# Cross-attention with routed FFN: project the values before the keys, with dummy matmuls ahead of the first load

## The chip, the cores and the metric

One NeuronCore of a Trainium2 chip runs the whole kernel. The metric is the device time of one execution in microseconds; it was 625.73 us before the change (median of three runs, 624.64 to 626.73).

## The reference

`x` is 8 batches of 128 rows by 512 columns and `ctx` has the same shape. In short:

```python
xn = layernorm(x)
q, k, v = xn @ Wq, ctx @ Wk, ctx @ Wv     # 32 query heads, 8 key and value heads, D = 128
q, k = rope(q, pos), rope(k, pos)         # q * cos + rotate_half(q) * sin
attn = softmax(where(mask == 0, -1e9, q @ k.T / sqrt(D)))
x = x + (attn @ v) @ Wo
h = layernorm(x)
w = top8(softmax(h @ router.T + router_bias))
x = x + h * sum(w) + w @ expert_bias
```

## The kernel before, in words

Five engines run five lists of instructions, written out by hand and held together by semaphores; nothing reorders them. SP issues nearly all loads, ACT (ScalarE) and DVE (VectorE) read PSUM, POOL (GpSimd) works in SBUF, and PE (TensorE) does all products.

Every float32 product is made of three matmuls: each operand is split into a rounded part `hi` (ACT copies it to float32r) and a rest `lo` (DVE or POOL subtracts), and PE adds hi·hi, hi·lo and lo·hi in one PSUM bank (`pair`, L904, and `three`, L910). A contraction over 512 columns has C = 4 chunks, so one output tile of 128 by 512, here called a unit, is 12 matmuls.

The work before the attention steps is 16 key units (8 heads, two halves of 512 tokens), 16 value units (two halves of the columns, 8 batches) and the first 7 query units. Units are counted by `u`; `proj_done` counts those that PE has finished and `proj_free` those whose bank has been read. Key units and the first value units walk through four banks (`proj0`, `proj1`, `outp0`, `outp1`), value and query units through two.

A key or query unit is then rotated, one unit after the other, over three engines: ACT copies it from PSUM with its halves swapped into one of two `rot` buffers (`swap_halves`, L462 and L463), POOL multiplies that by the sine (`rotate`, L343), DVE multiplies the bank by the cosine (`times_cos`, L645, which frees the bank) and adds the two (`add_rotated`, L651). The third engine's add frees the `rot` buffer for the unit after the next. A value unit only needs one DVE copy (`copy_values`, L686).

Weights pass through two rings in SBUF: `ring_a` (two slots: key and query weights) and `ring_b` (four slots: value and output weights). The semaphores `a_hi`, `a_lo`, `b_hi` and `b_lo` count the splits; a ring slot is loaded anew when its `lo` is done.

Two more things have to be transposed on PE on the way. The rotary table is gathered by eight indirect DMAs that POOL issues (L362) and is transposed in two halves (`transpose_table`, L916) behind the second and third key unit. The normalised `x` goes through two `x_norm` buffers and the banks `probT` and `attnT`: DVE normalises (L692), PE transposes (L963), ACT makes `xT_hi` (L473), DVE makes `xT_lo` (`lo_x`, L698). This is threaded through the value units, from the one numbered X_AFTER = 5 on.

Before the change the order is keys, values, queries. PE then computes the first scores (L984) once four queries are rotated.

Of the kernel before, what the change touches and what calls it, by code (L numbers as in the profile page):

```python
# [19 lines left out]
F32 = mybir.dt.float32  # L20
# [18 lines left out]
P = 128  # L39
# [13 lines left out]
U_K = 0  # L53
U_V = U_K + KV * NH
U_Q = U_V + KB * B
X_AFTER = 5
# [3 lines left out]
KEYS = [(0, 0), (1, 0), (0, 1), (1, 1)] + [(g, half) for g in range(2, KV) for half in range(NH)]  # L60
# [9 lines left out]
def xattn_ffn(nc, x, ctx, pos, mask, rope, wq, wk, wv, wo, router, router_bias, expert_bias, out):  # L70
    with ExitStack() as stack:
# [22 lines left out]
        table = at("table", [B, 2 * D], F32, 90)  # L94
        mask_in = at("mask_in", [B, S], I32, 98)
# [13 lines left out]
        wq_hi = at("wq_hi", [GH, C, D], F32R, 122)  # L109
        wq_lo = at("wq_lo", [GH, C, D], F32R, 130)  # L110

        wk_hi = at("wk_hi", [WK, C, D], F32R, 138)
        wk_lo = at("wk_lo", [WK, C, D], F32R, 146)
        qT = at("qT", [2, GH, W], F32, 138)
# [15 lines left out]
        x_norm = at("x_norm", [2, E], F32, 198)  # L130
# [34 lines left out]
        key_banks = proj + outp  # L165
# [17 lines left out]
        dma_out = [sem("dma_out0"), sem("dma_out1")]  # L183
        ident_done = sem("ident_done")
# [66 lines left out]
        def projection_bank(u):  # L251
            return key_banks[u % len(key_banks)] if u < U_V else proj[u % 2]
# [16 lines left out]
        def _(sp):  # L269
# [15 lines left out]
            for half in range(NH):  # L285
                sp.dma_start(ring_a[:, half, :], wk[half]).then_inc(dma_a[half], 16)
                for c in range(C):
                    cols = slice(half * W, (half + 1) * W)
                    sp.dma_start(ctx_in[:, c, cols], ctx[c * P:(c + 1) * P, cols]).then_inc(dma_ctx[half * C + c], 16)
            for r in range(RA, KV):  # L290
                sp.wait_ge(a_lo, r - RA + 1)
                sp.dma_start(ring_a[:, r % RA, :], wk[r]).then_inc(dma_a[r % RA], 16)
                if r == RA + 1:
                    sp.wait_ge(dma_table[B - 1], 16)
                    for half in range(NH):
                        rows = slice(half * HB, (half + 1) * HB)
                        sp.dma_start(resid[:, rows, :], x[rows].rearrange("b s e -> s b e")).then_inc(dma_x[half], 16)
                if r == RA + 2:
                    sp.dma_start(mask_in[:, :, :], mask).then_inc(dma_mask, 16)
                    sp.dma_start(routerT[:, :, :], router).then_inc(dma_router, 16)  # L300
                    sp.dma_start(ebias[:, :], expert_bias).then_inc(dma_ffn, 16)
                    sp.dma_start(rbias[:, :], router_bias.unsqueeze(0)).then_inc(dma_ffn, 16)
                if r == RA + 3:
                    for i in range(RB):
                        load_wv(i)
            for i in range(RB, KB * C):
                sp.wait_ge(b_lo, i - RB + 1)
                load_wv(i)
            load_wq(0, 0)
            load_wq(0, 1)  # L310
            for h in range(GH):
                load_wo(0, h)
# [25 lines left out]
        def _(pool):  # L338
# [22 lines left out]
            for b in range(B):  # L361
                pool.indirect_dma_start(table[:, b, :], None, rope,  # L362
                                        bass.IndirectOffsetOnAxis(ap=pos_idx[:, b:b + 1], axis=0),
                                        bounds_check=MAX_POS - 1).then_inc(dma_table[b], 16)
            for k, (g, half) in enumerate(KEYS):
                if g == 0:
                    pool.wait_ge(table_done, 2 * (half + 1))
                rotate((k, 0, 0), half)
                if k % NH == NH - 1:
                    i = k // NH  # L370
                    if i + 2 < KV:
                        lo_a(wk_lo[:, (i + 2) % WK], wk_hi[:, (i + 2) % WK], i % RA, i + 3)
                    if 3 <= i < 3 + C:
                        lo_b(wv_lo[0][:, i - 3, :], wv_hi[0][:, i - 3, :], (i - 3) % RB, i - 2)

            pool.wait_ge(power_done, 1)
            pool.wait_ge(var_done, 1)
            pool.tensor_tensor(x_rstd[:, :], x_var[:, :], power[:, :], ALU.pow).then_inc(rstd_done, 1)
            for i in range(C, 2 * C):
                lo_b(wv_lo[1][:, i - C, :], wv_hi[1][:, i - C, :], i % RB, i + 1)  # L380
            for h in range(GH):
                lo_a(wq_lo[:, h], wq_hi[:, h], h % RA, A_Q + h + 1)
# [71 lines left out]
        def _(act):  # L454
# [30 lines left out]

            for half in range(NH):
                wait_ring(act, dma_a, half, RA)
                hi_a(wk_hi[:, half], half)
                for c in range(C):
                    cols = slice(half * W, (half + 1) * W)  # L490
                    act.wait_ge(dma_ctx[half * C + c], 16)
                    act.activation(ctxT_hi[:, c, cols], ctx_in[:, c, cols], ACT.Copy).then_inc(ctx_hi, 1)
            for k in range(KV * NH):
                swap_halves((U_K + k, 0, 0), k)
                if 1 <= k <= NH:
                    copy_table(k - 1)
                if k % NH == NH - 1:
                    i = k // NH
                    if i + 2 < KV:

                        wait_ring(act, dma_a, i + 2, RA)
                        hi_a(wk_hi[:, (i + 2) % WK], i % RA)
                    if 3 <= i < 3 + C:
                        wait_ring(act, dma_b, i - 3, RB)
                        hi_b(wv_hi[0][:, i - 3, :], (i - 3) % RB)

            for i in range(C, 2 * C):

                wait_ring(act, dma_b, i, RB)
                hi_b(wv_hi[1][:, i - C, :], i % RB)  # L510
            for b in range(B - GH):
                hi_x(b)

            act.wait_ge(proj_done, U_V + B)
            for h in range(GH):
                wait_ring(act, dma_a, A_Q + h, RA)
                hi_a(wq_hi[:, h], h % RA)
                hi_x(B - GH + h)
# [123 lines left out]
        def _(dve):  # L642
# [10 lines left out]

            dve.wait_ge(dma_pos, 16)
# [6 lines left out]
            for half in range(NH):  # L661
                dve.wait_ge(a_hi, half + 1)
                dve.tensor_tensor(wk_lo[:, half], chunks(ring_a[:, half, :]), wk_hi[:, half].bitcast(F32), ALU.subtract).then_inc(a_lo, 1)
                for c in range(C):
                    cols = slice(half * W, (half + 1) * W)
                    dve.wait_ge(ctx_hi, half * C + c + 1)
                    dve.tensor_tensor(ctxT_lo[:, c, cols], ctx_in[:, c, cols], ctxT_hi[:, c, cols].bitcast(F32),
                                      ALU.subtract).then_inc(ctx_lo, 1)
            for k, (g, half) in enumerate(KEYS):
                dst = kT[:, g, half * W:(half + 1) * W]  # L670
                if g == 0:
                    dve.wait_ge(table_done, 2 * (half + 1))
                times_cos(U_K + k, k, 0, 0, dst, half)
                add_rotated(U_K + k, k, 0, 0, dst)
                if k % NH == NH - 1:
                    b = k // NH
                    if b % HB == 0:
                        dve.wait_ge(dma_x[b // HB], 16)
                    dve.bn_stats(x_stats[:, b, :], resid[:, b, :]).then_inc(x_counted, 1)
                if k == KV:  # L680
                    dve.wait_ge(dma_mask, 16)
                    dve.tensor_scalar(mask_bias[:, :, :], mask_in[:, :, :], 0.0, MASKED, ALU.is_equal, ALU.mult).then_inc(mask_done, 1)
            def copy_values(i):
                half, b = i // B, i % B
                dve.wait_ge(proj_done, U_V + i + 1)
                dve.tensor_copy(values[:, b, half * W:(half + 1) * W], proj[i % 2][:, :]).then_inc(proj_free, 1)  # L686
# [13 lines left out]

            for i in range(KB * B):
                copy_values(i)
                if i == 0:
# [5 lines left out]
                if i == X_AFTER - 2:  # L709
                    dve.wait_ge(rope_done, KV * NH)  # L710
                    dve.wait_ge(rstd_done, 1)
                if 0 <= i - X_AFTER + 2 < B:
                    normalise_x(i - X_AFTER + 2)
                if 0 <= i - X_AFTER - 1 < B:
                    lo_x(i - X_AFTER - 1)
# [187 lines left out]
        def _(pe):  # L903
# [22 lines left out]

            for k, (g, half) in enumerate(KEYS):
                u = U_K + k
                if g < 2 or half == 0:
                    pe.wait_ge(a_lo, g + 1)  # L930
                if k >= len(key_banks):
                    pe.wait_ge(proj_free, u - len(key_banks) + 1)
                cols = slice(half * W, (half + 1) * W)
                for c in range(C):
                    if g == 0:
                        pe.wait_ge(ctx_lo, half * C + c + 1)
# [208 lines left out]
```

## Time and profile before

| what | value |
|---|---|
| timed runs, median | 625.73 us |
| span of the profiled execution (first to last instruction) | 623.1 us |
| PE busy | 606.7 us, 97% of the span |
| DVE / ACT / POOL busy | 422.2 / 345.9 / 331.5 us |
| first matmul starts | 5.86 us after the span's start |
| first query matmul starts | 103.93 us |
| first score matmul starts | 120.22 us |

The profile records one execution, and of that execution it gives the span alone; the median of the timed runs stands 2.6 us above this span, which is what lies around the instructions. Times inside the kernel are counted from the span's start. A matmul's row lasts longer than the distance to the next one, because matmuls are pipelined; the distance between starts is what a matmul costs.

### The profile page before, as it was taken

The page shows a single profiled execution, that of the slowest core. Times are in us where ns is not written, and L with a number is a line of the kernel's source. Part 1 is how long each engine was busy: PE and PEld are TensorE (multiplying, and loading weights), DVE is VectorE, ACT ScalarE, POOL GpSimd, SP SyncE. Part 2 cuts the span into 40 slices and gives each one's busy share as a digit, 9 for nine tenths or more (in the row PEclk, how much of TensorE's full clock was granted, in tenths as well). Part 3 has the DMA queues.
Part 4 walks back from the last instruction along what each step waited for, and adds up shares of the span by engine and source line. Part 5 has one row for each costly group of instructions (what it writes and reads, how often), then busy time and mean ns, then how long its engine had stood idle before and what let it go on. Part 6 is the DMA issues. An engine that isn't in the chain of part 4 may idle for free.

```text
span 623.1 us, 10377 instructions
## 1 busy us (share of the span) xinstructions
PE 606.7 (97%) x3066; PEld 503.9 (81%) x3066; DVE 422.2 (68%) x712; ACT 345.9 (56%) x1006; POOL 331.5 (53%) x319
## 2 busy tenths in 40 slices
PE   6999999899999999999999999999999999999997
PEld 4787888688888888888888888888888888887774
DVE  4788453777667766776677667666766776669984
ACT  6555031576557655655665565557555755575543
POOL 5798421765338533853484347435643664364432
PEclk9999999999999999999999999999999999999997
DMA  7632210202003100310031003000300120000001
GB/s 253 247 110 83 68 41 28 68 18 52 1 1 102 35 1 1 101 34 0 0 101 34 0 0 115 20 0 12 106 17 0 34 67 0 0 2 2 34 36 66
DMA packets 15947, 29.41 MB, mean 47 GB/s; under 512 B 1906, under 2 KB 2290, under 8 KB 15922
## 3 DMA queue, kind: packets, MB, share of 16 engines
q1 hardware_dynamic: 15394, 28.06, 14.7%
q0 software_dynamic: 384, 1.05, 0.5%
q8 instruction: 12, 0.20, 0.1%
q14 instruction: 13, 0.11, 0.1%
q10 hardware_dynamic: 144, 0.00, 0.0%
HBM read 27.01 MB, written 2.10 MB: 47 GB/s over the span
## 4 chain that ended last, share of the span: by engine, by line
PE 86%; POOL 6%; DVE 3%; issue 2%; ACT 1%; DMA 1%; POOLq 0%; ACTq 0%; DVEq 0%
PE proj L906 11%; PE proj L908 11%; PE proj L907 11%; PE outp L1027 9%; PE outp L1029 9%; PE outp L1028 9%; PE score L984 9%; PE probT L997 4%; POOL rot L343 3%; PE attnT L906 2%; PE attnT L908 2%; PE attnT L907 2%; POOL wo_lo L352 1%; PE proj L1060 1%; POOL table L362 1%
## 5 line engine op out<-in xcount | busy, mean ns | idle before, releaser
L525 ACT ACTIVATE probs<-score,negmax 128x128 f32<-128x128 f32 x256 | 90.3, 365 | 61.3 <-DVE negmax L737 61.2
L343 POOL TENSOR_TENSOR rot<-rot,sinT 128x512 f32<-128x512 f32 x80 | 108.1, 1353 | 19.3 <-ACT rot L463 16.1
L462 ACT ACTIVATE rot<-proj 64x512 f32<-64x512 f32 x72 | 42.7, 594 | 130.0 <-PE proj L908 126.7
L729 DVE SCALAR_TENSOR_TENSOR score<-score,mask_bias 128x512 f32<-128x512 f32 x64 | 44.7, 698 | 97.8 <-PE score L984 97.8
L386 POOL TENSOR_TENSOR probs<-probs,rsum 128x512 f32<-128x512 f32 x64 | 66.6, 1040 | 83.0 <-DVE rsum L743 83.0
L1027 PE MATMUL outp<-wo_hi,oT_hi 128*128 128x512 f32 x256 | 107.0, 418 | 0.9 <-DVE oT_lo L772 0.9
L1029 PE MATMUL outp<-wo_hi,oT_lo 128*128 128x512 f32 x256 | 100.7, 393 | 0.0
L906 PE MATMUL proj<-xT_hi,wq_hi 128*128 128x512 f32 x256 | 100.0, 391 | 0.0
L1028 PE MATMUL outp<-wo_lo,oT_hi 128*128 128x512 f32 x256 | 99.9, 390 | 0.0
L908 PE MATMUL proj<-xT_hi,wq_lo 128*128 128x512 f32 x256 | 99.7, 389 | 0.0
L907 PE MATMUL proj<-xT_lo,wq_hi 128*128 128x512 f32 x256 | 99.6, 389 | 0.0
L651 DVE TENSOR_TENSOR qT<-qT,rot 128x512 f32<-128x512 f32 x64 | 76.9, 1201 | 26.6 <-POOL rot L343 26.6
L394 POOL TENSOR_TENSOR v_lo<-values,v_hi 128x128 fp32r<-128x128 f32 x64 | 30.3, 474 | 120.1 <-ACT v_hi L532 120.1
L984 PEld LDWEIGHTS score<-kT,qT 128*128 128x128 f32 x512 | 66.5, 191 | 9.7 <-issue 4.2
L984 PE MATMUL score<-kT,qT 128*128 (+1 forms) x512 | 67.9, 275 | 2.4 <-DVE qT L651 2.3
L1029 PEld LDWEIGHTS outp<-wo_hi,oT_lo 128*128 128x128 f32 x256 | 48.0, 188 | 11.4
L906 PEld LDWEIGHTS proj<-xT_hi,wq_hi 128*128 128x128 f32 x256 | 48.1, 188 | 10.4 <-issue 0.5
L908 PEld LDWEIGHTS proj<-xT_hi,wq_lo 128*128 128x128 f32 x256 | 48.0, 188 | 10.1
L1027 PEld LDWEIGHTS outp<-wo_hi,oT_hi 128*128 128x128 f32 x256 | 48.2, 188 | 9.9 <-DVE oT_lo L772 2.2
L907 PEld LDWEIGHTS proj<-xT_lo,wq_hi 128*128 128x128 f32 x256 | 48.1, 188 | 9.9
L1028 PEld LDWEIGHTS outp<-wo_lo,oT_hi 128*128 128x128 f32 x256 | 48.4, 189 | 8.3
L348 POOL TENSOR_TENSOR wq_lo<-ring_a,wq_hi 128x512 fp32r<-128x512 f32 x32 | 41.8, 1306 | 20.7 <-ACT wq_hi L466 20.7
(130 smaller groups left out, 1169.0 us busy)
## 6 DMA issues: line engine op xcount, KB each, us to landing
ring_a<-in_wq SPq DMA_DIRECT2D x32, 256.0 KB, 2.7
ring_b<-in_wo SPq DMA_DIRECT2D x32, 256.0 KB, 2.9
ring_a<-in_wk SPq DMA_DIRECT2D x8, 256.0 KB, 3.6
ctx_in<-in_ctx SPq DMA_DIRECT2D x8, 256.0 KB, 5.2
resid<-in_x SPq DMA_DIRECT2D x2, 1024.0 KB, 6.5
ring_b<-in_wv SPq DMA_DIRECT2D x8, 256.0 KB, 3.8
out<-ff_out SPq DMA_DIRECT2D x7, 256.0 KB, 2.0
mask_in<-in_mask SPq DMA_DIRECT2D x1, 512.0 KB, 7.9
```

The source lines that it names most:

```text
L343: pool.tensor_tensor(rot[:, k0 % 2, :], rot[:, k0 % 2, :], sinT[:, half * W:(half + 1) * W], ALU.mult).then_inc(sin_done, 1)
L386: pool.tensor_tensor(probs[:, p], probs[:, p], rsum[:, p, :].unsqueeze(2).broadcast_to([P, GH, S]), ALU.mult).then_inc(soft_done, 1)
L525: last = act.activation(probs[:, p, h, :], heads(score[p][:, :])[:, h, :], ACT.Exp, bias=negmax[:, p, h:h + 1], accum_out=sums[:, p, h:h + 1])
L651: dve.tensor_tensor(dst, dst, rot[:, k % 2, :], ALU.add).then_inc(rope_done, 1)
L729: dve.scalar_tensor_tensor(heads(score[p][:, :]), heads(score[p][:, :]), SCALE, mask_bias[:, b, :].unsqueeze(1).broadcast_to([P, GH, S]), ...
L906: pe.matmul(ps, s_hi, m_hi, start=start, stop=False)
L907: pe.matmul(ps, s_hi, m_lo, start=False, stop=False)
L908: return pe.matmul(ps, s_lo, m_hi, start=False, stop=stop)
L984: last = pe.matmul(score[p][:, h * S:(h + 1) * S], qT[:, half % 2, h, b % HB * S:(b % HB + 1) * S], kT[:, b0 // B + g, b * S:(b + 1) * S], ...
L1027: pe.matmul(outp[b % 2][:, :], oT_hi[:, cols], w[0], start=h == 0, stop=False)
L1028: pe.matmul(outp[b % 2][:, :], oT_hi[:, cols], w[1], start=False, stop=False)
L1029: pe.matmul(outp[b % 2][:, :], oT_lo[:, cols], w[0], start=False, stop=h == GH - 1).then_inc(o_done, 1)
```

## The change

Values now come first, then keys, then queries; all units before the queries walk through the four banks, and U_V is 0, U_K is 16.

* Ten dummy matmuls of 128 columns (WARM) on a zeroed `rot` run on PE before anything else.
* SP loads the first half of `ctx` and the first half of the value weights in turns, chunk by chunk. PE computes the first four value units together: for each chunk four hi·hi matmuls, one per bank, then four with `ctxT_lo`, then four with `wv_lo`.
* The table is transposed behind value units 5 and 7, and `x` behind the units 10 to 17, of which 16 and 17 are the first two key units.
* The first four key weights are split by POOL before the keys begin; in the key stage POOL splits one more key or query weight per pair of key units, and the value weights no longer fall in that stage.
* `x_norm` moves to the memory of `ring_b`, the table and the mask move to memory of `kT`, and key and query weights trade places.

The core of the diff (after the change DVE's L645, L651 and L698 are L659, L665 and L705, and PE's L963 is L984):

```diff
-U_K = 0
-U_V = U_K + KV * NH
-U_Q = U_V + KB * B
-X_AFTER = 5
-KEYS = [(0, 0), (1, 0), (0, 1), (1, 1)] + [(g, half) for g in range(2, KV) for half in range(NH)]
+U_V = 0
+U_K = U_V + KB * B
+U_Q = U_K + KV * NH
+TABLE_AFTER = 5, 7
+X_AFTER = 10
+WARM = 10
+KEYS = [(g, half) for g in range(KV) for half in range(NH)]
...
# SP
+            for c in range(C):
+                load_ctx(0, c)
+                load_wv(c)
+            for c in range(C):
+                load_ctx(1, c)
+            load_x(0)
+            for i in range(RB, KB * C):
+                sp.wait_ge(b_lo, i - RB + 1)
+                load_wv(i)
+            load_x(1)
+            for r in range(RA):
+                sp.dma_start(ring_a[:, r, :], wk[r]).then_inc(dma_a[r], 16)
...
# POOL, behind the eight table gathers
+            pool.wait_ge(b_lo, C)
+            for i in range(C, 2 * C):
+                lo_b(wv_lo[1][:, i - C, :], wv_hi[1][:, i - C, :], i % RB, i + 1)
+            pool.wait_ge(power_done, 1)
+            pool.wait_ge(var_done, 1)
+            pool.tensor_tensor(x_rstd[:, :], x_var[:, :], power[:, :], ALU.pow).then_inc(rstd_done, 1)
+            for r in range(WK):
+                lo_a(wk_lo[:, r], wk_hi[:, r], r % RA, r + 1)
...
# DVE
+            dve.memset(rot[:, 0, :], 0.0).then_inc(warm_done, 1)
...
+            def x_stage(u):
+                if 0 <= u - X_AFTER + 2 < B:
+                    normalise_x(u - X_AFTER + 2)
+                if 0 <= u - X_AFTER - 1 < B:
+                    lo_x(u - X_AFTER - 1)
...
                 times_cos(U_K + k, k, 0, 0, dst, half)
                 add_rotated(U_K + k, k, 0, 0, dst)
+                x_stage(U_K + k)
...
# PE
+            pe.wait_ge(warm_done, 1)
+            for i in range(WARM):
+                pe.matmul(attnT[:, 0:P], rot[:, 0, 0:P], rot[:, 0, 0:P], start=True, stop=True)
+            early = range(len(early_banks))
+            for c in range(C):
+                pe.wait_ge(ctx_hi, c + 1)
+                pe.wait_ge(b_hi, c + 1)
+                for b in early:
+                    pe.matmul(projection_bank(U_V + b)[:, :], ctxT_hi[:, c, b * S:(b + 1) * S], wv_hi[0][:, c, :],
+                              start=c == 0, stop=False)
+                pe.wait_ge(ctx_lo, c + 1)
...
+                pe.wait_ge(b_lo, c + 1)
...
+            def transpose_x(b):
+                pe.wait_ge(norm_done, b + 1)
...
+                if b >= 2:
+                    pe.wait_ge(x_lo, b - 1)
...
             for k, (g, half) in enumerate(KEYS):
...
+                pe.wait_ge(proj_free, u - len(early_banks) + 1)
...
+                if 0 <= u - X_AFTER < B:
+                    transpose_x(u - X_AFTER)
```

**PE at the program's start.** Before, the first rows are key matmuls, each chunk waiting for its `ctxT_lo`:

```order
L906 MATMUL proj<-ctxT_hi,wk_hi 128x512 [waits ctx_lo,a_lo]
L907 MATMUL proj<-ctxT_lo,wk_hi 128x512
L908 MATMUL proj<-ctxT_hi,wk_lo 128x512
L906 MATMUL proj<-ctxT_hi,wk_hi 128x512 [waits ctx_lo]
L907 MATMUL proj<-ctxT_lo,wk_hi 128x512
```

After, the same place on PE:

```order
L956 MATMUL attnT<-rot 128x128 [waits warm_done]
L956 MATMUL attnT<-rot 128x128 x9
L964 MATMUL proj<-wv_hi,ctxT_hi 128x512 [waits b_hi,ctx_hi]
L964 MATMUL proj<-wv_hi,ctxT_hi 128x512
L964 MATMUL outp<-wv_hi,ctxT_hi 128x512 x2
L968 MATMUL proj<-wv_hi,ctxT_lo 128x512 [waits ctx_lo]
L968 MATMUL proj<-wv_hi,ctxT_lo 128x512
L968 MATMUL outp<-wv_hi,ctxT_lo 128x512 x2
L972 MATMUL proj<-wv_lo,ctxT_hi 128x512 [waits b_lo]
```

The dummies stand ahead of the first wait for a load, and each wait now guards four matmuls that are ready without the `lo` parts.

**DVE where x is split (`xT_lo`).** Before, each split stands behind a copy of values, which waits for PE alone:

```order
L686 COPY values<-proj 128x512 [waits proj_done]
L692 TENSOR_SCALAR x_norm<-resid,x_mv,x_rstd 128x512 [waits x_ps]
L698 TENSOR_TENSOR xT_lo<-probT,xT_hi 128x4x128 [waits x_hi]
L686 COPY values<-proj 128x512 [waits proj_done]
L692 TENSOR_SCALAR x_norm<-resid,x_mv,x_rstd 128x512 [waits x_ps]
L698 TENSOR_TENSOR xT_lo<-attnT,xT_hi 128x4x128 [waits x_hi]
```

After, at the last value unit and the first two key units:

```order
L693 COPY values<-outp 128x512 [waits proj_done]
L699 TENSOR_SCALAR x_norm<-resid,x_mv,x_rstd 128x512 [waits x_ps]
L705 TENSOR_TENSOR xT_lo<-probT,xT_hi 128x4x128 [waits x_hi]
L659 TENSOR_TENSOR kT<-proj,cosT 128x512 [waits rot_done,table_done,mask_done]
L665 TENSOR_TENSOR kT<-kT,rot 128x512 [waits proj_free,sin_done]
L705 TENSOR_TENSOR xT_lo<-attnT,xT_hi 128x4x128 [waits x_hi]
L659 TENSOR_TENSOR kT<-proj,cosT 128x512 [waits rot_done,table_done]
```

Three of the eight splits (b = 5, 6, 7) now stand behind the rotation of a key, which waits for ACT and POOL.

**PE behind the second key unit**, after the change; the rows ahead are the end of that unit, the rows behind the start of the third:

```order
L934 MATMUL proj<-ctxT_lo,wk_hi 128x512
L935 MATMUL proj<-ctxT_hi,wk_lo 128x512
L984 MATMUL attnT<-ident,x_norm 128x128 [waits x_lo,norm_done]
L984 MATMUL attnT<-ident,x_norm 128x128 x3
L933 MATMUL outp<-ctxT_hi,wk_hi 128x512 [waits proj_free,a_lo]
```

The last transpose of `x` (b = 7) asks for six splits, so for the one of b = 5, the third-last row of the DVE fence above (`xT_lo<-attnT`), and the third key unit stands behind it.

## Rows read from the trace of the kernel before

**Rows 1.** The page's head: span, then busy time and instructions of the engines.
```profile
span 623.1 us, 10377 instructions
PE 606.7 (97%) x3066; PEld 503.9 (81%) x3066; DVE 422.2 (68%) x712; ACT 345.9 (56%) x1006; POOL 331.5 (53%) x319
```

**Rows 2.** Stretch, length, busy PE, PEld, DVE, ACT, POOL (count), granted clock, DMA, GB/s.
```profile
5.86:103.93 98.07, 96.55 (x433) 77.78 (x433) 62.27 (x89) 41.23 (x70) 59.12 (x43) 1.00 0.36 119
```

**Rows 3.** Timeline of PE, start: us, duration, instruction, [idle before <-releaser].
```profile
5.86 0.77 PE L906 MATMUL proj<-ctxT_hi,wk_hi 128*128 128x512 f32 x1 [5.86 <-DVE ctxT_lo L667]
...
9.99 0.63 PE L908 MATMUL proj<-ctxT_hi,wk_lo 128*128 128x512 f32 x1
...
11.22 0.39 PE L906 MATMUL proj<-ctxT_hi,wk_hi 128*128 128x512 f32 x1
```

**Rows 4.** Timeline of PE: two waits in the key stage.
```profile
18.67 0.63 PE L922 MATMUL probT<-ident,table 128*128 128x128 f32 x4 [0.74 <-DMA table<-in_rope,pos_idx]
...
50.33 0.50 PE L906 MATMUL outp<-ctxT_hi,wk_hi 128*128 128x512 f32 x1 [0.38 <-POOL wk_lo L348]
```

**Rows 5.** Timeline of PE: two neighbouring transposes of x among the value units.
```profile
72.86 0.60 PE L963 MATMUL probT<-ident,x_norm 128*128 128x128 f32 x4
...
76.06 0.60 PE L963 MATMUL attnT<-ident,x_norm 128*128 128x128 f32 x4
```

**Rows 6.** Timeline of all engines: first queries, up to the first scores.
```profile
103.93 0.39 PE L906 MATMUL proj<-xT_hi,wq_hi 128*128 128x512 f32 x1
104.13 0.69 DVE L686 COPY values<-proj 128x512 f32<-128x512 f32 x1 [2.03 <-PE proj L908]
...
106.65 0.39 PE L906 MATMUL proj<-xT_hi,wq_hi 128*128 128x512 f32 x1
...
106.90 0.59 ACT L462 ACTIVATE rot<-proj 64x512 f32<-64x512 f32 x1 [10.38 <-PE proj L908]
...
108.17 1.29 POOL L343 TENSOR_TENSOR rot<-rot,sinT 128x512 f32<-128x512 f32 x1 [12.96 <-ACT rot L463]
...
109.42 1.29 POOL L352 TENSOR_TENSOR wo_lo<-ring_b,wo_hi 128x512 fp32r<-128x512 f32 x1
109.50 1.77 DVE L651 TENSOR_TENSOR qT<-qT,rot 128x512 f32<-128x512 f32 x1 [0.68 <-POOL rot L343]
...
120.22 1.13 PE L984 MATMUL score<-kT,qT 128*128 128x128 f32 x8 [2.26 <-DVE qT L651]
121.11 0.48 PE L906 MATMUL proj<-xT_hi,wq_hi 128*128 128x512 f32 x1
```

**Rows 7.** Timeline of DVE, POOL and ACT: key rotations.
```profile
29.69 0.69 DVE L651 TENSOR_TENSOR kT<-kT,rot 128x512 f32<-128x512 f32 x1
...
34.95 1.53 POOL L343 TENSOR_TENSOR rot<-rot,sinT 128x512 f32<-128x512 f32 x1 [0.46 <-ACT rot L463]
...
36.51 1.77 DVE L651 TENSOR_TENSOR kT<-kT,rot 128x512 f32<-128x512 f32 x1 [0.59 <-POOL rot L343]
...
39.11 0.59 ACT L462 ACTIVATE rot<-proj 64x512 f32<-64x512 f32 x1 [1.52 <-PE proj L908]
...
55.13 0.59 ACT L462 ACTIVATE rot<-outp 64x512 f32<-64x512 f32 x1 [2.35 <-DVE kT L651]
```

**Rows 8.** Timeline of POOL and ACT: start, and ACT's waits for loads.
```profile
0.74 0.20 POOL L354 MEMSET ident<- 128x128 f32 x1 [0.29 <-POOLq L1140]
...
3.69 0.63 ACT L466 ACTIVATE wk_hi<-ring_a 128x512 fp32r<-128x512 f32 x1 [1.03 <-DMA ring_a<-in_wk]
4.36 0.63 ACT L492 ACTIVATE ctxT_hi<-ctx_in 128x512 fp32r<-128x512 f32 x1
...
6.29 1.23 ACT L492 ACTIVATE ctxT_hi<-ctx_in 128x512 fp32r<-128x512 f32 x2 [1.30 <-DMA ctx_in<-in_ctx]
...
11.63 0.63 ACT L492 ACTIVATE ctxT_hi<-ctx_in 128x512 fp32r<-128x512 f32 x1 [0.42 <-DMA ctx_in<-in_ctx]
```

**Rows 9.** Timeline of POOL: the reciprocal root of the variance of x.
```profile
62.70 1.68 POOL L378 TENSOR_TENSOR x_rstd<-x_var,power 128x8 f32<-128x8 f32 x1 [2.82 <-DVE x_var L708]
```

More of the change, by code:

```diff
@@ L292, in _ @@
                 sp.dma_start(ring_a[:, r % RA, :], wk[r]).then_inc(dma_a[r % RA], 16)
[L293 to L308, printed above, removed]
             load_wq(0, 0)
             load_wq(0, 1)
+            sp.wait_ge(x_ps, B)
             for h in range(GH):
@@ L368, in _ @@
                 rotate((k, 0, 0), half)
[L369 to L382, printed above, removed]
+                if half == NH - 1 and g + WK < KV:
+                    r = g + WK
+                    lo_a(wk_lo[:, r % WK], wk_hi[:, r % WK], r % RA, r + 1)
+                elif half == NH - 1:
+                    h = g + WK - KV
+                    lo_a(wq_lo[:, h], wq_hi[:, h], h % RA, A_Q + h + 1)
             def soften(p, count):
@@ L507, in _, with hi_ctx @@
[L507 to L518, printed above, removed]
+            def hi_ctx(half, c):
+                cols = slice(half * W, (half + 1) * W)
+                act.wait_ge(dma_ctx[half * C + c], 16)
+                act.activation(ctxT_hi[:, c, cols], ctx_in[:, c, cols], ACT.Copy).then_inc(ctx_hi, 1)
@@ new lines, in hi_wv, with hi_wk @@
+            def hi_wv(i):
+                wait_ring(act, dma_b, i, RB)
+                hi_b(wv_hi[i // C][:, i % C, :], i % RB)
+            def hi_wk(r):
+                wait_ring(act, dma_a, r, RA)
+                hi_a(wk_hi[:, r % WK], r % RA)
+            for c in range(C):
+                hi_ctx(0, c)
+                hi_wv(c)
+            for c in range(C):
+                hi_ctx(1, c)
+            for i in range(C, 2 * C):
+                hi_wv(i)
+            for half in range(NH):
+                copy_table(half)
@@ new lines, in _ @@
+            act.wait_ge(proj_done, U_V + B)
+            for r in range(RA):
+                hi_wk(r)
+            for b in range(U_K - X_AFTER):
+                hi_x(b)
+                if b < RA:
+                    hi_wk(RA + b)
+            for k, (g, half) in enumerate(KEYS):
+                swap_halves((U_K + k, 0, 0), k)
+                if U_K + k - X_AFTER < B:
+                    hi_x(U_K + k - X_AFTER)
+                if half == NH - 1 and g + WK < KV:
+                    hi_wk(g + WK)
+                elif half == NH - 1:
+                    h = g + WK - KV
+                    wait_ring(act, dma_a, A_Q + h, RA)
+                    hi_a(wq_hi[:, h], h % RA)
@@ L927, in _ @@
             for k, (g, half) in enumerate(KEYS):
                 u = U_K + k
[L929 removed]
+                if half == 0:
                     pe.wait_ge(a_lo, g + 1)
[L931 to L932 removed]
+                pe.wait_ge(proj_free, u - len(early_banks) + 1)
                 cols = slice(half * W, (half + 1) * W)
[L934 to L938 removed]
```

171 lines of the change are left out of this document (84 added, 87 removed).

## The prediction

> **What bounds the kernel now.** I read four views in this order. The page's head shows a kernel bound by PE: 606.7 of 623.1 us busy, the next engine at 68% [rows 1]. So a change can only give back what PE loses by waiting or by running slowly, and the change touches only what stands ahead of the first scores. The busy time by stretch shows how little that is: from the first key matmul to the last value matmul PE is busy 96.55 of 98.07 us [rows 2]. The granted clock reads 1.00 there, but the timeline of PE's start shows the lower level: the 12 matmuls from 5.86 to 11.22 take 5.36 us, and the row at 9.99 lasts 0.63 us where the one at 11.22 lasts 0.39 [rows 3]. One query unit of 12 matmuls takes 106.65 - 103.93 = 2.72 us at the full 2.4 GHz, 0.227 us each [rows 6], so half of those 5.36 us, **2.64 us**, is lost to the 1.2 GHz level and to waits for `ctx` chunks. The timelines of the later stages give the waits.
>
> **What PE must do, and what it loses.** Up to the first query matmul there are 384 matmuls of 0.227 = 87.2 us. Eight transposes of x cost 3.20 (72.86 to 76.06, with one unit between) - 2.72 = 0.48 each, 3.8 [rows 5]. The 16 table transposes cost about what eight 128-column matmuls cost twice, 2 x 0.89 (120.22 to 121.11) = 1.8 [rows 6]. Sum 92.8. The first query starts at 103.93, the first matmul at 5.86 [rows 3, 6]: 98.1 us, so **5.3 us are lost** on the way: 2.64 at the start; 0.90 waiting for the table (0.74 idle and 0.16 for the pipelined end of the matmul ahead, 0.39 - 0.227) and 0.54 for a key weight that POOL splits late (0.38 + 0.16) [rows 4]; 1.2 in smaller waits of that kind.
>
> **The change, part by part.**
>
> *Start.* DVE zeroes `rot` from about 0.74, when POOL does its first memset [rows 8]; 512 columns take between that row's 0.20 and a DVE pass's 0.69 [rows 6], so PE begins its dummies near 1.3. A float32 matmul is two passes on PE: four score matmuls of 128 columns and two batches of them stand as x8 within 0.89 us, 0.111 a pass [rows 6]; at the low clock 0.222. Ten dummies are 20 passes, 4.4 us, and end at about 5.8. The first `ctx` chunk and the next load had landed by 3.69 and 4.36 and cost ACT 0.63 each [rows 8], so both `hi` parts are there by 5.0: the dummies, not the loads, set the start, **5.8 against 5.86**. Bounds 5.0 (loads) and 6.2 (late memset). In the trace the clock rose before 11.22, about 5 us after the first matmul; counted from 1.3 that is near 6, so the first real matmuls run at full clock, give or take a few at 0.2 each.
>
> *Chunk by chunk.* Loads come about 0.8 us apart (6.29 to 11.63 for seven of them) [rows 8], a chunk needs two, 1.5 us, and gives PE 12 matmuls, 2.72 us. PE stays behind the loads. The four banks finish one pitch apart, and DVE's copy starts 0.43 after the last matmul of its tile and takes 0.69 (104.13 less 103.70, one pitch ahead of 103.93) [rows 6], so value unit 4 finds its bank 0.43 + 0.69 + 0.05 - 4 x 0.227 = 0.3 us late. **Cost 0.3.**
>
> *Table, value weights, x.* These become free: the last gather was in by 18.67 [rows 4], and value unit 5 ends near 5.8 + 10.9 + 0.3 + 5.4 = 22.4. The statistics stand on DVE behind value units 4 and 7. Unit 7 ends at 28.7; one copy, four statistics and the aggregates, some six passes of 0.69, the root on POOL at 1.68 [rows 9], and one normalise at 0.69 make 35.5, while PE asks for it after unit 10, near 37.8. Cover 2 us; a late `x` would cost what exceeds it. On SP `x`, then the key weights and the mask, queue behind the wait for the first four value splits (about 11 us), and are wanted from 20 us on.
>
> *Keys.* POOL loses the value splits of this stage and has four key weights ready beforehand, so the 0.54 goes. But one new wait comes. The last transpose of x, behind the second key unit, wants the split b = 5, which stands on DVE behind the first key's rotation. From the start of that key's last matmul: 0.48 until ACT starts (106.42, one pitch ahead of 106.65, to 106.90), 1.27 for ACT's two copies (to 108.17) [rows 6], 1.56 until DVE may add (34.95 to 36.51), 0.69 for the add with POOL idle (29.69) [rows 7], 0.69 for the split: 4.7. PE gets there after 0.23 + 0.48 + 2.72 = 3.4. **Cost 1.2**, between 1.0 and 2.3 (the add at 1.77 as in row 36.51). Behind it waits the third key unit, and with it all that follows.
>
> *First queries.* Keys now end where values ended, so the last key's rotation lies in front of the first query's. Before, POOL had been idle for 12.96 us when it took the first query's product at 108.17, 4.24 after the first query matmul [rows 6]. Now the last key's product (1.53) and one weight split (1.29) occupy it from 1.5 to 4.3: it is just free. DVE however adds that key until about 4.8 (1.77 from 3.0), and a product beside it takes POOL longer (1.53 against 1.29). POOL's pair of product and `wo` split, about 2.9, is longer than PE's 2.72, so what is late there stays late up to the scores. **Cost 0.5**, between 0 (POOL free in time) and 1.2 (DVE late by a whole add).
>
> **Sum.** First query: 5.8 + 92.8 + 0.3 + 1.2, and 0.1 for the clock, = 100.2 instead of 103.93, 3.7 earlier. First scores 3.7 - 0.5 = 3.2 earlier; everything behind them is the same program in the same order and moves as a whole. The span of the profiled execution would be 623.1 - 3.2 = 619.9, and with the 2.6 us around it **622.5 us**, 0.5% under the median of 625.73.
>
> **The rivals.**
>
> *A. The dummies do not bring the clock up, or not in time.* Then the low level lasts about 5 us into the real work, and half of it, 2.3, is lost: 624.8. For it: what lifts the clock was seen here with 512 columns only [rows 3], and the dummies are 128 wide and all zeros. Against: PE is as continuously busy with them. The Trainium skill, TensorE: Matmul & The Clock Gate, Part 4, says that PE transposes do not count as busy for the clock as other matmuls do; were it so for these narrow dummies, this rival would hold, though they are ordinary matmuls. Its Part 1 says that the number of slow matmuls at a start varies from run to run, 6, 11 or 14 in its own measurements; by that the 2.64 would be an estimate of 1.3 to 3.1. Chance 0.13. If the dummies are slower than I take them, or a few small waits add up to over 1.3, the outcome is the same; 0.06 for that.
>
> *B. The keys' rotation falls behind (slower).* The place is the ring of two `rot` buffers over ACT, POOL and DVE. From 39.11 to 55.13 five keys took 16.02, 3.20 each [rows 7], when POOL had a value split in each pair. If it stayed so for 16 keys, the last key would be 16 x 0.48 = 7.7 late, and so would the queries and the first scores: 630.2. It turns the sign from 2.72 + 3.2 / 16 = 2.92 per key on. For it: product, add and copies with their gaps (1.27 + 1.56 + 1.77 + 0.1) make 4.7 per round of two keys, against 5.44 that PE takes. Against: that still fits, and the value splits are gone. Chance 0.07.
>
> *C. The new waits are hidden.* No wait at the second key (1.2) and none at the queries (0.5): 620.8. For it: each rests on one order of a few operations with gaps of 0.3 to 1 us. Chance 0.17.
>
> My forecast keeps 0.57.
>
> **How the numbers follow.** A measurement of this kernel can tell about 0.3% (1.9 us) from no change. Forecast and C are faster by more: 0.74. A and its like lie within: 0.19. B is slower: 0.07. The range runs from C with a start 0.2 earlier, 620.6, to A with 0.4 for a late memset, 625.2; B lies outside it.
>
> **What would show it.** Right: 20 dummy passes from about 1.3, the first real matmul near 5.8 and rows of 0.39 us within the first few; no wait of PE for the table; a wait of about 1 us in front of the transposes behind the second key unit, released by DVE's `xT_lo`; first query near 100.2, first score near 117. Wrong: rows of 0.63 until 10 us (A), key rotations more than 2.9 apart with PE waiting for a bank (B), or a wait for `x_norm` behind value unit 10, which I hold to be covered.

## The result

The changed kernel took **623.59 us** (median of 5 runs, 622.48 to 624.01), the kernel before in the same job 626.14 (5 runs): ratio 0.9956, 95% interval 0.9937 to 0.9975. A second job, told below, gave 622.87 and 0.9950 (0.9936 to 0.9964). The forecast was 622.5, from 620.6 to 625.2.

### The profile page after: what moved, and what is told of

It is laid out like the page before. It is cut to its first block, busy times and chain, and to the rows that moved or that the text cites. A ratio compares the mean times of both kernels' runs of the same rounds, so it can differ in the third digit from the quotient of the medians.

```text
span 621.8 us, 10424 instructions
## 1 busy us (share of the span) xinstructions
PE 609.8 (98%) x3086; PEld 508.5 (82%) x3086; DVE 422.3 (68%) x715; ACT 346.6 (56%) x1006; POOL 325.9 (52%) x317
## 4 chain that ended last, share of the span: by engine, by line
PE 91%; POOL 4%; DVE 2%; issue 1%; ACT 1%; DMA 1%; SPq 0%; ACTq 0%; DVEq 0%; POOLq 0%
PE proj L933 11%; PE proj L935 10%; PE proj L934 10%; PE outp L1077 9%; PE outp L1079 9%; PE outp L1078 9%; PE score L1034 9%; PE probT L1047 4%; PE attnT L933 2%; PE attnT L935 2%; PE attnT L934 2%; PE outp L935 2%; PE outp L933 2%; PE outp L934 2%; POOL rot L350 2%; POOL wo_lo L359 1%
## 5 line engine op out<-in xcount | busy, mean ns | idle before, releaser
L665 DVE TENSOR_TENSOR qT<-qT,rot 128x512 f32<-128x512 f32 x64 | 76.9, 1201 | 26.6 <-POOL rot L350 26.5
L539 ACT ACTIVATION_READ_ACCUMULATOR probs<-score,negmax 128x1 f32 x256 | 52.0, 203 | 0.0
```

Source lines behind the costliest of these rows:

```text
L539: last = act.activation(probs[:, p, h, :], heads(score[p][:, :])[:, h, :], ACT.Exp, bias=negmax[:, p, h:h + 1], accum_out=sums[:, p, h:h + 1])
L665: dve.tensor_tensor(dst, dst, rot[:, k % 2, :], ALU.add).then_inc(rope_done, 1)
```

## The profile after

The page's head of the changed kernel, with the rows that answer to [rows 1]: PE's busy time is higher than before, though the span is shorter: the dummies count as busy for 4.18 us.

```profile
span 621.8 us, 10424 instructions
PE 609.8 (98%) x3086; PEld 508.5 (82%) x3086; DVE 422.3 (68%) x715; ACT 346.6 (56%) x1006; POOL 325.9 (52%) x317
```

The timeline of the changed kernel, all engines, from the start to the first scores:

```profile
1.46 4.18 PE L956 MATMUL attnT<-rot 128*128 128x128 f32 x20 [1.46 <-DVE rot L668]
...
5.22 0.63 ACT L477 ACTIVATE wv_hi<-ring_b 128x512 fp32r<-128x512 f32 x1 [1.03 <-DMA ring_b<-in_wv]
...
5.99 0.70 PE L964 MATMUL proj<-wv_hi,ctxT_hi 128*128 128x512 f32 x2 [0.35 <-ACT wv_hi L477]
...
8.83 0.62 PE L964 MATMUL proj<-wv_hi,ctxT_hi 128*128 128x512 f32 x2
...
17.35 0.47 PE L933 MATMUL proj<-wv_hi,ctxT_hi 128*128 128x512 f32 x1 [0.20 <-DVE values L693]
...
22.92 1.04 PE L949 MATMUL score<-ident,table 128*128 128x128 f32 x8
...
38.31 0.60 PE L984 MATMUL probT<-ident,x_norm 128*128 128x128 f32 x4
...
60.40 0.69 DVE L665 TENSOR_TENSOR kT<-kT,rot 128x512 f32<-128x512 f32 x1 [0.64 <-POOL rot L350]
...
61.01 0.68 DVE L705 TENSOR_TENSOR xT_lo<-attnT,xT_hi 128x512 fp32r<-128x512 f32 x1
...
61.84 0.63 PE L984 MATMUL attnT<-ident,x_norm 128*128 128x128 f32 x4 [0.95 <-DVE xT_lo L705]
...
100.42 0.39 PE L933 MATMUL proj<-xT_hi,wq_hi 128*128 128x512 f32 x1
...
103.22 1.77 DVE L665 TENSOR_TENSOR kT<-kT,rot 128x512 f32<-128x512 f32 x1 [0.67 <-POOL rot L350]
...
104.67 1.48 POOL L350 TENSOR_TENSOR rot<-rot,sinT 128x512 f32<-128x512 f32 x1 [0.23 <-ACT rot L471]
...
115.02 1.74 DVE L665 TENSOR_TENSOR qT<-qT,rot 128x512 f32<-128x512 f32 x1 [0.57 <-POOL rot L350]
...
116.90 1.36 PE L1034 MATMUL score<-kT,qT 128*128 128x128 f32 x8 [2.25 <-DVE qT L665]
117.91 0.78 PE L933 MATMUL proj<-xT_hi,wq_hi 128*128 128x512 f32 x1
118.49 0.63 PE L934 MATMUL proj<-xT_lo,wq_hi 128*128 128x512 f32 x1
```

Down to the row at 116.90 this is close to what was forecast. The dummies run from 1.46, the twelve matmuls of the first chunk take 8.83 - 5.99 = 2.84 us, the full clock from the first of them on. The transposes of the table (22.92) and of `x` (38.31) stand without a wait. The wait behind the second key unit is there, 0.95 us, released by DVE's `xT_lo` behind the first key's add. The first query starts 3.51 us sooner than before, the first scores 3.32 [rows 6].

Then comes what the forecast did not have. The row at 118.49 lasts 0.63 us, as the slow ones of [rows 3] did. The busy time by stretch, with [rows 2]'s columns, shows the granted clock:

```profile
114.30:116.90 2.60, 0.35 (x2) 0.03 (x1) 2.03 (x3) 1.18 (x2) 2.60 (x3) 1.00 0.39 101
117.40:121.20 3.80, 3.80 (x14) 3.12 (x13) 1.99 (x3) 1.22 (x7) 0.49 (x1) 0.55 0.19 66
612.60:620.00 7.40, 6.03 (x14) 3.02 (x13) 2.95 (x11) 1.86 (x5) 2.52 (x2) 0.50 0.23 86
```

PE is all but idle ahead of the first scores (0.35 of 2.60 us), and behind them it runs for 3.8 us at a granted clock of 0.55, nearly all of it at 1.2 GHz. Of the 3.32 us that it led at the first scores, 1.71 are left at the first transpose of probabilities (126.75, before 128.46). The last row is the end of the kernel, where the clock is halved in every execution, before and after.

## The experiments

Two questions stood open: whether that fall of the clock belongs to the change, and whether the terms of the sum (dummies, the wait behind the second key, the chain to the first scores) are of the size that was forecast. Each diff is against the changed kernel unless it says otherwise. Jobs are the unit of comparison: kernels e1 to e4 shared one, e5 to e8 one, e9 to e11 one.

### e1: the kernel before, again

> The kernel before, unchanged, to see the granted clock of each of its executions. Theory G (the clock drops for a moment after the wait in front of the first scores, in most executions of either kernel, and costs about 1.6 us where it does): the timed executions show two levels, most of them near a mean clock of 0.990 and 626 us, few near 0.993 and 624.7 us. Theory N (only the changed kernel suffers that drop, and it is where its gain went): all executions near 0.993, the first scores at full clock.

Measured: 626.78 us (12 runs), ratio to itself 1.0005 (0.9992 to 1.0017). Its profiled execution had a span of 625.1 us, not the 623.1 of the profile ahead of the prediction. Its timeline of PE at the first scores:

```profile
120.02 1.45 PE L984 MATMUL score<-kT,qT 128*128 128x128 f32 x8 [2.26 <-DVE qT L651]
```

The busy time by stretch, ahead of and behind that row:

```profile
114.00:119.80 5.80, 3.76 (x16) 2.51 (x14) 4.64 (x6) 3.00 (x5) 5.80 (x5) 1.00 0.34 90
120.50:123.90 3.40, 3.40 (x13) 2.82 (x13) 1.99 (x3) 0.81 (x5) 0.50 (x1) 0.53 0.26 75
```

The same fall at the same place, in the kernel before. So it does not belong to the change; the execution that the prediction was made against happened to be without it. The timed executions agree with theory G: four took 625.13 to 625.36 us at a mean granted clock of 0.992 or 0.993, the other eight 626.47 to 627.84 us at 0.989 to 0.991. e5 shows the other side, the changed kernel without a fall.

### e5: the changed kernel, again

> The changed kernel, unchanged, beside the others on this chip, to see how its executions fall into two levels. If like is set against like (executions whose clock dropped behind the first scores against such, others against others), the change should be worth 3.0 to 3.4 us at either level, as at the first scores (116.9 against 120.0 to 120.2); the rival is that the level itself, more often the low one in the changed kernel, took part of the gain.

Measured: 622.87 us (6 runs), ratio 0.9950 (0.9936 to 0.9964), profiled span 620.8. Its wait ahead of the first scores is as long as the others:

```profile
117.24 1.13 PE L1034 MATMUL score<-kT,qT 128*128 128x128 f32 x8 [2.30 <-DVE qT L665]
```

Yet the stretch behind it has the full clock:

```profile
117.70:121.20 3.50, 3.50 (x21) 3.02 (x21) 1.99 (x3) 0.89 (x5) 0.52 (x1) 1.00 0.29 73
```

With four executions the two kernels can be compared like with like. "Fall" says whether the clock fell behind the first scores; the numbers are the starts of PE's rows in us:

| execution | fall | first query | first scores | first probabilities transposed | last such transpose | span |
|---|---|---|---|---|---|---|
| before | no | 103.93 | 120.22 | 128.46 | 598.84 | 623.1 |
| changed (e5) | no | 100.75 | 117.24 | 125.46 | 595.94 | 620.8 |
| before (e1) | yes | 103.72 | 120.02 | 129.83 | 600.34 | 625.1 |
| changed | yes | 100.42 | 116.90 | 126.75 | 597.14 | 621.8 |

Without the fall the change leads by 2.98, 3.00 and 2.90 us, with it by 3.12, 3.08 and 3.20; 3.0 to 3.4 was expected. The pairs are not alike in everything: e5 lost 0.55 us to slow matmuls at its start. A fall costs (126.75 - 116.90) - (125.46 - 117.24) = 1.63 us. The last 24 us add a little of either sign, since the halved clock at the kernel's end begins sooner in one execution than in another: 24.26 us from the last transpose to the end in the first row, 24.86 in the second, 24.76 and 24.66 in the others.

### e2: PE kept busy ahead of the first scores

```diff
                 if j == GH:
                     pe.wait_ge(table_done, 2 * NH)
+                    for _ in range(9):
+                        pe.matmul(attnT[:, :], xT_hi[:, 0, 0:P], xT_hi[:, 0, 0:W], start=True, stop=True)
```

> The changed kernel with nine idle matmuls (512 columns, 2.0 us, result never read) on PE in front of the first scores, where it waited 2.4 us. Theory G: the first scores start at 116.9 as before, no low clock behind them, span near 620.3, time about 622.0, 1.6 under the changed kernel. Theory N (the drop in the changed kernel's profiled execution is not due to that wait): the drop appears as often and the time stays at 623.6.

Measured: 622.53 us (5 runs), ratio 0.9942 (0.9927 to 0.9956); profiled span 619.5. The nine matmuls, whose results nothing reads, fill the wait. Timeline of PE in e2:

```profile
114.48 2.20 PE L1140 MATMUL attnT<-xT_hi 128*128 128x512 f32 x9
116.87 1.16 PE L1034 MATMUL score<-kT,qT 128*128 128x128 f32 x8 [0.19 <-DVE qT L665]
```

The busy time of the stretch behind, in e2:

```profile
117.40:121.20 3.80, 3.80 (x24) 3.30 (x23) 2.01 (x4) 1.17 (x7) 0.54 (x1) 1.00 0.23 69
```

The scores start when they did (116.87), the wait is 0.19 us instead of 2.25, and the clock stays at 1.00: 24 matmul rows begin in 3.8 us where the changed kernel had 14. One execution without a fall is no proof, as e5 had none either. But no profile with a shorter wait at this place shows a fall (e7 to e11 below), so PE's idle time is the likely condition of it, though not a sufficient one. Theory G's time of 622.0 was missed by 0.5 us. In the timed runs the gain is 0.3 to 1.1 us against the changed kernel's two medians, with intervals that overlap; as not every execution falls, it should be less than 1.63, and its size stays open.

### e4: without the dummies

```diff
-WARM = 10
+WARM = 0
```

> The changed kernel without its ten dummy matmuls. Theory 1 (the dummies are what brings the clock up early): the first real matmul stays near 6.0, since the loads set it, but matmuls run at the low level until about 10 to 11; first query and first scores about 2.2 us later, time about 625.8. Theory 2 (the clock comes up by itself as soon as chunks are computed without gaps, the dummies are idle ornament): time 623.6, unchanged.

Measured: 624.80 us (11 runs), ratio 0.9977 (0.9968 to 0.9986). Timeline of PE:

```profile
5.58 1.20 PE L964 MATMUL proj<-wv_hi,ctxT_hi 128*128 128x512 f32 x2 [5.58 <-ACT wv_hi L477]
...
8.28 1.06 PE L968 MATMUL outp<-wv_hi,ctxT_lo 128*128 128x512 f32 x2
...
9.93 0.63 PE L972 MATMUL outp<-wv_lo,ctxT_hi 128*128 128x512 f32 x2
10.40 0.63 PE L964 MATMUL proj<-wv_hi,ctxT_hi 128*128 128x512 f32 x2
```

A row of two matmuls lasts 1.06 us at 8.28 and 0.63 from 9.93 on, and the second chunk starts at 10.40 instead of 8.83: the dummies are worth **1.57 us**, and 1.61 at the first query (102.03 against 100.42). 2.2 was expected. The slow matmuls do cost about that, as the first chunk takes 10.40 - 5.58 = 4.82 us instead of 2.84, 1.98 more; but without the dummies it also begins 0.41 us sooner than in the changed kernel's profile.

### e6: the dummies in the kernel before

Against the kernel before: the memset of `rot` on DVE and the ten dummies ahead of PE's first key matmul, as in the change.

```diff
+            dve.memset(rot[:, 0, :], 0.0).then_inc(warm_done, 1)
...
+            pe.wait_ge(warm_done, 1)
+            for i in range(WARM):
+                pe.matmul(attnT[:, 0:P], rot[:, 0, 0:P], rot[:, 0, 0:P], start=True, stop=True)
```

> The kernel before with the ten dummy matmuls alone. Theory 1 (the dummies are worth what they are in the changed kernel, some 1.6 us): first scores near 118.5, time 624.7. Theory 2 (in the old order PE only reaches the next wait earlier: the chunks of ctx, then the table, whose last gather ends the wait near 18.5 whatever PE does): the wait for the table grows from 0.9 to about 2, first scores at 120.0, time unchanged within 0.4 us.

Measured: 626.56 us (12 runs), ratio 1.0008 (0.9997 to 1.0019): no gain. Timeline of PE:

```profile
12.26 0.39 PE L911 MATMUL proj<-ctxT_hi,wk_lo 128*128 128x512 f32 x1
14.67 1.06 PE L925 MATMUL score<-ident,table 128*128 128x128 f32 x8 [2.02 <-DMA table<-in_rope,pos_idx]
```

PE starts the last matmul ahead of the table's first half 1.45 us sooner than in the profile before (12.26 against 13.71; there the transposes began at 14.11 without a wait) and then waits 2.02 us for the gather. The second half, which there waited 0.74 [rows 4], waits no more and starts at 18.35 instead of 18.67; e1, without dummies, was there at 18.38. So in the old order the gather takes back what the dummies gave, as theory 2 had it. The first scores do come at 119.43, 0.59 us ahead of e1's, mainly as a wait of 0.70 for a key weight ahead of 50.10 in e1 has no counterpart here; whether that is the dummies' doing is not shown. Nor does it show in the time, but nine of the twelve timed executions had a mean clock of 0.990 or less, against six of seventeen of the kernel before, so more falls can hide a small gain. The order alone (e4) gives a ratio of 0.9977, the order and the dummies 0.995.

### e3: the split of x no longer behind the first key

In DVE's `x_stage` the split b = 5 is done behind the last value unit, ahead of the first key's rotation.

```diff
-                if 0 <= u - X_AFTER - 1 < B:
+                if 0 <= u - X_AFTER - 1 < B and u != U_K:
                     lo_x(u - X_AFTER - 1)
+                if u == U_K - 1:
+                    lo_x(u - X_AFTER)
```

> The changed kernel with one operation moved on DVE: the split of x for b = 5 stands behind the last value unit instead of behind the first key's rotation. Theory 1 (the wait of 1.1 us at the second key is on the path): that wait is gone, the first query and the first scores start about 1.1 us earlier (99.3 and 115.8), time about 622.5. Theory 2 (the keys' rotation would hold PE back anyway, so the wait only moves): first scores at 116.9 still, time 623.6.

Measured: 621.83 us (6 runs), ratio 0.9931 (0.9915 to 0.9946). The wait is gone: the transposes stand at 61.33 behind those at 58.11, 3.22 apart as in [rows 5]. The first query starts at 99.88, only 0.54 sooner than in the changed kernel (99.3 was expected), as in this execution some of the first matmuls were slow and the second chunk began at 9.42 instead of 8.83. From there to the first query it is 1.13 us less, so theory 1 held.

### e7 and e8: the output weights split later, alone and with e3's edit

In the chain to the first scores DVE's adds last 1.77 us where they begin beside a split of POOL, 0.69 where POOL is idle [rows 6, 7]. Here POOL splits the first output weight behind the fourth query's product, the other three behind the fifth (the expectation of e7 names another place):

```diff
                 rotate((KV * NH + j, 0, 0), j // GH % NH)
-                if j < GH:
-                    lo_b(wo_lo[:, j, :], wo_hi[:, j, :], j, KB * C + j + 1)
+                if j == GH - 1:
+                    lo_b(wo_lo[:, 0, :], wo_hi[:, 0, :], 0, KB * C + 1)
                 if j == GH:
+                    for h in range(1, GH):
+                        lo_b(wo_lo[:, h, :], wo_hi[:, h, :], h, KB * C + h + 1)
                     soften(0, 1)
```

> The changed kernel with POOL's four splits of output weights behind the third query's rotation instead of one behind each of the first four. Theory 1 (the first scores wait for POOL's chain of rotation and split, 2.9 us a query): the four rotations keep PE's pace of 2.7, the wait in front of the first scores shrinks from 2.4 to about 1 us or less, first scores near 115.2, no drop of the clock behind them, time about 620.5 to 621.5. Theory 2 (the splits are needed just as early and the wait moves to the first output products): first output products no earlier than now, time 623.5.

> The changed kernel with both edits, the split of x for b = 5 ahead of the first key and the output weights split late. If the two waits are independent: first query near 99.3, first scores near 114.1, time about 619.5; if the second edit only uncovers what the first one gained: as the better of the two alone.

Measured: e7 622.56 us (6 runs), ratio 0.9941 (0.9928 to 0.9954); e8 621.11 (6 runs), 0.9918 (0.9904 to 0.9932). Timeline of e8, all engines:

```profile
7.37 0.63 ACT L499 ACTIVATE ctxT_hi<-ctx_in 128x512 fp32r<-128x512 f32 x1 [2.65 <-DMA ctx_in<-in_ctx]
...
8.80 0.70 PE L968 MATMUL proj<-wv_hi,ctxT_hi 128*128 128x512 f32 x2 [0.27 <-issue]
...
110.42 0.69 DVE L667 TENSOR_TENSOR qT<-qT,rot 128x512 f32<-128x512 f32 x1 [0.68 <-POOL rot L350]
...
113.06 1.25 POOL L359 TENSOR_TENSOR wo_lo<-ring_b,wo_hi 128x512 fp32r<-128x512 f32 x1
113.13 1.74 DVE L667 TENSOR_TENSOR qT<-qT,rot 128x512 f32<-128x512 f32 x1 [0.67 <-POOL rot L350]
...
115.01 1.13 PE L1038 MATMUL score<-kT,qT 128*128 128x128 f32 x8 [1.80 <-DVE qT L667]
```

The third query's add (110.42), with no split beside it, takes 0.69 us; the fourth's (113.13) begins 0.07 behind a split and takes 1.74. From the first query to the first scores it is now 115.01 - 99.38 = 15.63 us (15.59 in e7) against 16.48, so 0.9 us less. The first scores were expected near 114.1 in e8 and 115.2 in e7 and came at 115.01 and 116.18: the fourth add still runs beside a split, so the wait shrank to 1.80 us and not to 1. Behind this wait the clock stayed at 1.00 in both. The Trainium skill, SBUF — State Buffer, section Who interferes with whom, says that a DVE instruction with two SBUF inputs contends with a GpSimd instruction that reads SBUF; the rows agree, as the add, which reads `qT` and `rot`, is long beside a split, and the product with the cosine, which reads one input from PSUM, is 0.69 or 0.68 throughout.

Against e5 of the same job, e7 is 0.3 us faster in the median, less than 0.9; part of it goes to a wait of 0.49 us at the first output projection that e5 does not have. The early split (e3's edit) is worth 1.45 us between e7 and e8, and 1.21 at the first query (100.59 to 99.38), of which 0.07 arose at the second chunk (8.87 to 8.80).

The two rows at the top show the start. e8's first chunk began at 5.55, sooner than the 5.99 of the changed kernel, but the second chunk of `ctx` reached ACT only at 7.37, after a wait of 2.65 us; ACT copied the weights of that chunk behind it, until 8.65, and PE began it at 8.80. The changed kernel got there without a wait at 8.83: in e8 the sooner start was lost again to a load. It is the same in e10, whose first chunk began at 5.16:

```profile
8.74 0.70 PE L969 MATMUL proj<-wv_hi,ctxT_hi 128*128 128x512 f32 x2 [0.58 <-issue]
```

### e9: the same move in the kernel before

> The kernel before with POOL's splits of the output weights moved behind the fourth and fifth query product, as in the run with the changed kernel. Theory: the wait of 2.3 us ahead of the first scores is not the change's own, but a price of DVE's adds and POOL's products running beside those splits (1.77 instead of 0.69 us for an add, 1.74 instead of 1.29 for a product), in both orders alike; then the first scores come 0.7 to 1.0 us sooner after the first query matmul here too (16.29 before, 15.3 to 15.6 now), and the time falls by up to 0.9 us, to 625.0 to 625.8. Rival: the splits only hurt where a key's rotation lies in front of the queries; then the distance stays at 16.1 to 16.3 and the time does not move.

Measured: 625.25 us (12 runs), before 626.26 (17 runs) in the same job, ratio 0.9984 (0.9974 to 0.9995). First query 103.62, first scores 119.19, 15.57 apart instead of 16.29, the wait 1.81 instead of 2.26, and a clock of 1.00 behind it. The theory held: this price was there in both orders.

### e10 and e11: the splits later still, and e8 again

e10 has e3's edit and moves the splits once more:

```diff
                 if j == GH:
+                    for h in range(2):
+                        lo_b(wo_lo[:, h, :], wo_hi[:, h, :], h, KB * C + h + 1)
                     soften(0, 1)
+                if j > GH:
+                    h = j - GH + 1
+                    lo_b(wo_lo[:, h, :], wo_hi[:, h, :], h, KB * C + h + 1)
```

> The changed kernel with the early x split, and the output weights' splits moved further: none before the fourth query product, two behind the fifth, one each behind the sixth and seventh. Theory: the add of the fourth query no longer runs beside a split (0.69 instead of 1.74 us), so PE waits 0.7 to 1.0 instead of 1.8 us for the first scores, and no stretch of halved clock follows; first query to first score 14.5 to 14.8 us (15.63 in the run with both edits). Whether the end gains as much is open: if the later splits come in time for the first output projection, 0.8 us less than the run with both edits; rival: they do not, PE waits there by what was gained, and the time stays within 0.3 us of it.

> The run with both edits once more, on the chip of the two other runs, so that they can be compared with it: 620.2 to 621.6 us, a ratio of 0.990 to 0.994.

Measured: e10 622.85 us (6 runs), ratio 0.9951 (0.9936 to 0.9966); e11 620.90 (6 runs), 0.9920 (0.9902 to 0.9937). Timeline of e10, DVE and PE:

```profile
112.98 0.69 DVE L668 TENSOR_TENSOR qT<-qT,rot 128x512 f32<-128x512 f32 x1 [0.68 <-POOL rot L350]
...
113.82 1.13 PE L1039 MATMUL score<-kT,qT 128*128 128x128 f32 x8 [0.76 <-DVE qT L668]
...
127.63 0.77 PE L938 MATMUL attnT<-pT_hi,v_hi 128*128 128x512 f32 x1 [2.20 <-POOL v_lo L402]
128.19 0.63 PE L939 MATMUL attnT<-pT_lo,v_hi 128*128 128x512 f32 x1
```

The busy time of e10 in the stretch behind that wait:

```profile
127.60:130.80 3.20, 3.17 (x12) 2.91 (x13) 2.73 (x5) 1.29 (x3) 2.93 (x3) 0.50 0.34 87
```

The first half of the theory held: the add takes 0.69, PE waits 0.76, first query to first scores is 113.82 - 99.30 = 14.52 us, and no fall follows. But at the end it came out worse than the rival had it. The splits now stand ahead of POOL's `v_lo` for the first product with the values; PE waits 2.20 us there, and behind that wait the clock falls to 0.50. The time is 1.95 us above e11's, where the rival allowed 0.3; e11 itself lies where it was expected.

## Why the prediction was right, and where it was not

**The bound and the mechanism: right.** What PE lost ahead of the first scores was what could be won, and the first scores came at 116.90 (117.24 in e5) where about 117 was forecast. Like with like the lead there is 3.0 to 3.1 us, forecast 3.2; the medians differ by 2.55 and 3.12 us in the two jobs.

**The start: the time right, the reason only in part.** 5.8 was forecast for the first real matmul, set by the dummies and not by loads, which were put at 5.0. The dummies cost about what was worked out (20 passes in 4.18 us, ended at 5.64; the x8 of the scores in [rows 6] is one batch, four matmuls of two passes). But the loads were later: in the changed kernel's own profile the first matmul waited 0.35 us for `wv_hi`, a load, and began at 5.99, and in e4, without dummies, it began at 5.58. "PE stays behind the loads" failed too. In six of the eight profiles with the dummies in the new order the second chunk began between 8.74 and 8.88, whether the first had begun at 5.16 (e10) or at 6.04 (e2), and in four of them (e7, e8, e10, e11) PE waited 0.27 to 0.58 us for it. So the loads of the first two chunks set the pace there, some 0.3 us later than the 5.8 + 2.72 of the forecast.

**The clock at the start: right.** Rival A is excluded: in the changed kernel the first real matmul already runs at full clock, behind dummies of 128 columns of zeros, where in e4 the slow rows last until past 9 us. Its price of 2.3 is about what e4 shows, 1.98 us on the first chunk. How many real matmuls are still slow varies from one execution to the next: none in six of the eight profiles, two or three in e5 (0.55 us lost), about four in e3 (0.83). The Trainium skill, TensorE: Matmul & The Clock Gate, Part 1, says that the number of slow matmuls at a start varies from run to run, and these profiles agree. The forecast's 0.1 us lies between them.

**The small waits: right.** Bank wait at value unit 4: 0.20 idle and 0.16 for the pipelined end, 0.36, forecast 0.3. Wait behind the second key: 0.95 idle and 0.16 for the pipelined end, 1.11, forecast 1.2, and e3 and e8 show that it was worth 1.1 at the first query, so rival C is excluded for that wait. Table and `x` were covered. The keys' rotation kept up, which excludes rival B: from the third key unit (62.22) to the first query 14 units take 38.20 us, 2.73 each. One step was luck: of the 5.3 us lost before, 1.2 in "smaller waits" stand in no term of the new sum, and no reason is given. It came out so, as 100.42 - 5.99 - 92.8 - 0.36 - 1.11 leaves 0.16 us.

**The chain to the first scores: too dear.** 0.5 was forecast, 16.48 - 16.29 = 0.2 measured. The last key's add does run until 104.99, and the first query's product does last longer beside it (1.48 against 1.29), but POOL was free when it was wanted (104.67, 4.25 behind the first query, 4.24 before). Only those 0.2 remained. The wait of 2.3 us itself stood in both kernels and was taken as given; with POOL's splits moved away from DVE's adds it fell to 0.76 in e10, and to 1.81 in the kernel before (e9).

**"Everything behind them moves as a whole": wrong.** Behind the first scores an execution can lose 1.6 us to a fall of the clock, in either kernel, and the halved clock at the end starts sooner or later. The one execution before had no fall, the one after had it. Subtracting the two spans gives 1.3 us, which is neither kernel's gain. The same step hid in the 2.6 us "around" the instructions: every run after has 1.8 (623.59 with a span of 621.8). If as much lay around the first profile, 0.8 of the 2.6 was only that a quick execution had been profiled. Since 623.1 + 2.6 met the median before, this did not show in the total.

**What stays open.** Why one execution falls behind a wait of 2.3 us and the next does not; and how much of the timed gain of e2, e7 and e9 is due to fewer falls. What the new order gives without the dummies (0.9977 in e4) was not taken apart into chunks, table and key weights.

## What to carry to other kernels

Before a lead is subtracted from another execution, look whether the two had the same clock at each long wait of PE: take a second profile of the kernel before, and compare like with like. Warming PE up pays only as far as what stands behind the warm part does not wait for a load: 1.57 us here, and no measurable time in e6 for the same dummies. And when work is moved off a chain on a shared engine, ask who stands behind it at its new place: one step later gave 0.9 us at the first scores and the best version (e8 and e11, ratio 0.992), two steps later took it all back.

## What the runs showed of the hardware

* The granted clock can fall inside dense work. Behind waits of PE of 2.20 to 2.30 us it was near 0.5 for some 3 us in six of eight places (the changed kernel, e1, e3, e4, e6, and at `v_lo` in e10; not in the profile before nor in e5), and it fell in none of the four with 1.80 or 1.81 (e7, e8, e9, e11), nor behind the 2.02 us for the table in e6. The Trainium skill, TensorE: Matmul & The Clock Gate, Part 1, tells of a kernel whose waits for loads between groups of matmuls make the clock drop; here it was a semaphore wait for DVE or POOL, and one fall cost 1.63 us.
* A DVE add of 128x512 took 1.74 to 1.77 us where a POOL split began just before it, and 0.69 alone. With the splits moved away from the first three queries, first query to first scores took 15.63 us instead of 16.48 (e8), and away from the fourth too, 14.52 (e10).
